# A decoder block on one core: its first block rebuilt with two buffers, alternating batches and early loads

## The chip, the cores and the metric

The kernel runs on one core of one Trainium2 chip. The metric is the device time of one execution in microseconds. A core has a matrix engine (TensorE, PE in the profile, with PEld for its weight loads), a vector engine (VectorE, DVE), an activation engine (ScalarE, ACT), a general engine (GpSimd, POOL) and a synchronisation engine (SyncE, SP) that here issues every DMA. Each engine takes its own instructions strictly in order, and engines meet only at semaphores. All of the kernel's matrix work that is spoken of here is in float32, and each such matmul stands in the trace as two instructions; a transpose stands as one.

## The reference, cut to what matters

The input x has 4 batches of 512 tokens and 512 channels. The part that matters here is a layer norm of x, projections of the normalised rows, and the gates of a gated delta rule:

```python
x = _layernorm(x)                                   # mean and variance over 512 channels
qkv   = einsum('bth,ch->btc', x, W_qkv)             # 16 key, 16 query, 32 value heads of 128
z     = einsum('bth,vh->btv', x, W_z)
b_raw = einsum('bth,nh->btn', x, W_b)               # 32 logits per token
a_raw = einsum('bth,nh->btn', x, W_a)               # 32 logits per token
conv  = silu(sum_j w[:, j] * shifted(qkv, j))       # 4 taps
beta  = sigmoid(b_raw)
decay = exp(-exp(A_log) * softplus(a_raw + dt_bias))
# per head: state = state*decay + k (x) (v - k.state)*beta ; o = q.state
# y = o*silu(z), rms norm, out = y @ W_out, residual
```

After it come a cross attention to a context and a quantised feed-forward layer with gelu. Neither is touched.

## The kernel before, in words

The program has three blocks, each of which all engines leave together: `prepare`, `delta_net` and `cross_and_ffn`.

`prepare` normalises x, transposes it so that channels lie on partitions, computes the 64 gate logits per token, and makes the gates' running sums. A batch is 4 tiles of 128 tokens. In a hardware loop over the batches (`Fori(0, B)` on each engine) DVE takes the statistics of the four tiles (L156, L159), POOL makes the inverse deviations (L194, L197), DVE normalises tile after tile into `xln` (L164), PE transposes each in four pieces into one of two PSUM tiles `ps_t` (L213), ACT copies each to `xts` (L245), SP stores `xts` to a scratch in memory (L140), and PE multiplies all four tiles by the logit weights `wab_sb` (L219), which ACT copies to `raw` (L248). There is one buffer each of `xln`, `xts`, `ps_ab` and the statistics, so tile j of the next batch is normalised only after tile j of this one was transposed, which in turn stands behind the 16 logit matmuls on PE. Then, outside the loop, DVE and ACT turn the logits into log decays `glog` and into beta (L170 to L187), PE multiplies `glog` by tables of ones and zeros (L229, L234), ACT copies the results to `a_since` and `scal` (L261 to L266), and SP stores `a_since` to the scratch `rows_scratch` (L144).

`delta_net` makes 32 passes: 4 batches by 8 groups of 2 key, 2 query and 4 value heads. Its order is written out by hand; PE, DVE, ACT and POOL run a software pipeline in which each pass prepares the keys of the next. Before the first pass SP loads `xt` (L466), the key and query half of the weights (L473), the running sums `since`, four loads that each spread one row over 32 partitions (L463), `nw` (L476), the taps `cw` (L484), and the value half of the weights (L487), `wz_sb`, `wn`, `wout_sb` and `b_xacc`. DVE first clears buffers (L1028 to L1036), and PE and POOL wait for the first four of these (`blank`). Then pass 0 starts: PE projects (L541), ACT and DVE convolve (L823, L1050, L837, L1059), PE transposes the keys (L600), DVE and ACT get their norms, DVE bounds `since` into `E` (L1068), POOL scales it (L1304, L1311), DVE multiplies it with the products of the keys (L1141), and POOL inverts 32 by 32 blocks by elimination (L1328, L1331), on whose result (L1123) the rest of the pass waits.

Of the kernel before, what the change touches and what calls it, by code (L numbers as in the profile page):

```python
# [58 lines left out]
def build(nc, x, ctx, wqkv, wz, wab, convw, dtb, alog, normw, wout, wffn, consts, out):  # L59
# [8 lines left out]
    with ExitStack() as whole:  # L68
        con = whole.enter_context(nc.sbuf_tensor("con", [P, CONST_COLS], F32))
        with ExitStack() as ab:  # L70
            scal = ab.enter_context(nc.sbuf_tensor("scal", [P, KINDS, B * G, NC * HG], F32))
            prepare(nc, x, wab, dtb, alog, consts, xT_dram, rows_dram, con, scal)
            delta_net(nc, x, wqkv, wz, convw, normw, wout, wffn, xT_dram, x1_dram, rows_dram, ffn, con, scal)
        cross_and_ffn(nc, ctx, ffn, x1_dram, con, out)


def prepare(nc, x, wab, dtb, alog, consts, xT_dram, rows_dram, con, scal):

    with ExitStack() as ctx:
# [8 lines left out]
        stats, mv = sb("stats", [P, NC, 6]), sb("mv", [P, NC, 2])  # L88
        vareps, rstd, mhalf = sb("vareps", [P, NC]), sb("rstd", [P, NC]), sb("mhalf", [P, 1])
        xacc = sb("a_x", [P, NT, HID])  # L90
        xln = sb("xln", [P, NC, HID])
        xts = sb("xts", [P, HC, T])
# [3 lines left out]
        ps_ab = ctx.enter_context(nc.psum_tensor("ps_ab", [P, 512], F32))  # L96
# [11 lines left out]

        credited = (s_tr, s_xts, s_raw, s_store, s_ab, s_xln)
        spare = sb("a_spare", [P, len(credited)])  # L110
# [13 lines left out]

        block = ctx.enter_context(nc.Block())

        @block.sync
        def _(sp):
# [17 lines left out]
            sp.wait_ge(s_store, 2 * 16 * B + 1)  # L146

        @block.vector
        def _(dve):
            dve.memset(mhalf[:, :], -0.5).then_inc(s_half, 1)  # L150
            for i, semaphore in enumerate(credited):
                dve.memset(spare[:, i:i + 1], 0.0).then_inc(semaphore, 1)
            with dve.Fori(0, B) as b:
                dve.wait_ge(s_x, (b + 1) * 16)
                for j in range(NC):
                    dve.bn_stats(stats[:, j, :], xacc[:, bass.ds(b * NC + j, 1), :]).then_inc(s_stat, 1)  # L156
                for j in range(NC):
                    wait_apart(dve, s_half, 1, s_stat, b * NC + (j + 1))
                    dve.bn_aggr(mv[:, j, :], stats[:, j, :]).then_inc(s_mv, 1)  # L159
                dve.wait_ge(s_rstd, b + 1)  # L160
                dve.wait_ge(s_mv, b * NC + NC)
                for j in range(NC):
                    dve.wait_ge(s_tr, b * NC + (j + 1))
                    dve.tensor_scalar(xln[:, j, :], xacc[:, bass.ds(b * NC + j, 1), :].rearrange("p a h -> p (a h)"),  # L164
                                      mv[:, j, 0:1], rstd[:, j:j + 1], ALU.subtract, ALU.mult).then_inc(s_xln, 1)
# [24 lines left out]
        def _(pool):  # L190
            pool.wait_ge(s_half, 1)
            with pool.Fori(0, B) as b:
                wait_apart(pool, s_half, 1, s_mv, (b + 1) * NC)
                pool.tensor_scalar(vareps[:, :], mv[:, :, 1], 1e-5, None, ALU.add).then_inc(s_ve, 1)  # L194
                pool.wait_ge(s_ve, b + 1)
                pool.wait_ge(s_xln, b * NC + 1)
                pool.tensor_tensor(rstd[:, :], vareps[:, :], mhalf[:, 0:1].to_broadcast([P, NC]),  # L197
# [3 lines left out]
        def _(pe):  # L201
# [3 lines left out]
            with pe.Fori(0, B) as b:  # L205
                for j in range(NC):
                    pe.wait_ge(s_xln, b * NC + (j + 2))
                    if j >= 2:
                        pe.wait_ge(s_xts, b * NC + j)
                    else:  # L210
                        pe.wait_ge(s_xts, b * NC + 1)
                    for k in range(HC):
                        last = pe.transpose(ps_t[j % 2][:, k * P:(k + 1) * P], xln[:, j, k * P:(k + 1) * P], ident)  # L213
                    last.then_inc(s_tr, 1)
                pe.wait_ge(s_raw, b + 1)
                for j in range(NC):
                    pe.wait_ge(s_xts, b * NC + (j + 2))
                    for k in range(HC):
                        last = pe.matmul(ps_ab[:, j * 64:(j + 1) * 64], xts[:, k, j * P:(j + 1) * P],  # L219
                                         wab_sb[:, k, :], start=(k == 0), stop=(k == HC - 1))  # L220
                last.then_inc(s_ab, 1)

            pe.wait_ge(s_gate, B + 1)
# [13 lines left out]
        def _(act):  # L237
            act.wait_ge(s_w, 48)
            act.activation(nega[:, :], alog_sb[:, :], ACT.Exp).then_inc(s_ea, 1)
            with act.Fori(0, B) as b:  # L240
                act.wait_ge(s_store, b * 16 + 1)
                act.wait_ge(s_ab, b + 1)
                for j in range(NC):
                    act.wait_ge(s_tr, b * NC + (j + 2))
                    act.activation(xts[:, :, j * P:(j + 1) * P],  # L245
# [1782 lines left out]
```

## Time and profile before

| | |
|---|---|
| median of 3 runs | 3569.13 us (3564.77 to 3569.31) |
| the profiled execution's own time | 3564.41 us |
| its span | 3562.4 us |
| first block, 0 to about 88.4 us | PE busy 52.74 us |
| from there to 180 us (start of the passes) | PE busy 64.00 of 91.56 us |
| 180 to 3050 us (the passes) | PE busy 2810.75 of 2870.00 us |
| 3050 us to the end (attention, feed-forward) | PE busy 435.97 of 512.40 us |

PE is busy 94% of the span. The time lies in three stretches: a first block with gaps, the fill of the first pass, and passes in which PE hardly stops. A busy PE can still run at the lower of its two clock levels; the row PEclk shows what share of full speed was granted.

### The profile page before, as it was taken

To read this page: it belongs to the slowest core of one execution; us is meant where nothing else is said; L and a number is where in the kernel's file an instruction comes from. 1 tells how busy PE (TensorE), PEld (TensorE's weight loads), DVE (VectorE), ACT (ScalarE), POOL (GpSimd) and SP (SyncE) were. 2 spreads that over 40 slices of the span, in tenths; PEclk is the share of its full clock that TensorE was granted. 3 is DMA by queue.
4 is the path that set the end of the run, shared out by engine and by line. 5 is a ranking of instruction groups with operands and counts; after the bars stand their busy time and mean duration, and the time that the engine had idled before them with its cause. 6 is when DMAs were issued, how large, how long until landed. Compare 5 with 4: busy or idle time off the path is not lost. (4 is left out here: it accounts for less than half of the span.)

```text
span 3562.4 us, 64354 instructions
## 1 busy us (share of the span) xinstructions
PE 3363.4 (94%) x20112; PEld 2044.4 (57%) x20112; DVE 2284.1 (64%) x4049; ACT 1730.4 (49%) x4472; POOL 1666.9 (47%) x3100
## 2 busy tenths in 40 slices
PE   5699999999999999999999999999999999789997
PEld 4355556566656565565555555555556566455553
DVE  2565666666666666666666666666666666389987
ACT  2344444444444444444444444444444444366664
POOL 0455555464555555555555555555555555112221
PEclk9899999999999999999999999999999999799998
DMA  3422112222211222222222222222222220320000
GB/s 117 134 66 64 54 55 65 66 65 67 86 54 57 60 65 65 66 77 89 65 66 65 66 65 66 77 90 65 66 65 66 66 65 18 105 69 9 12 9 15
DMA packets 120729, 228.45 MB, mean 64 GB/s; under 512 B 56512, under 2 KB 58688, under 8 KB 106176
## 3 DMA queue, kind: packets, MB, share of 16 engines
q1 hardware_dynamic: 120384, 224.15, 20.8%
q8 instruction: 180, 2.95, 0.3%
q14 instruction: 165, 1.35, 0.1%
HBM read 206.28 MB, written 17.84 MB: 63 GB/s over the span
## 5 line engine op out<-in xcount | busy, mean ns | idle before, releaser
L541 PE MATMUL A<-xt,wqkv_sb 128*128 128x512 f32 x2048 | 1012.4, 633 | 21.0 <-DMA cw<-in_convw 14.9
L1050 DVE SCALAR_TENSOR_TENSOR cv<-A,cw,cv 128x511 f32<-128x511 f32 (+2 forms) x768 | 573.6, 747 | 263.8 <-ACT cv L823 245.7
L541 PEld LDWEIGHTS A<-xt,wqkv_sb 128*128 128x128 f32 x2048 | 398.6, 204 | 428.6 <-issue 419.6
L586 PE MATMUL A<-wz_sb,xt 128*128 128x512 f32 x1024 | 470.0, 597 | 10.7 <-issue 10.5
L611 PE MATMUL A<-wout_sb,yT 128*128 128x512 f32 x1024 | 463.8, 595 | 11.1 <-ACT yT L890 11.1
L1331 POOL TENSOR_TENSOR Xs<-Xs,Xd 128x126 f32<-128x126 f32 (+22 forms) x992 | 391.4, 395 | 78.1
L1328 POOL TENSOR_TENSOR Xd<-As,Xs 128x126 f32<-128x126 f32 (+22 forms) x992 | 375.5, 379 | 76.7 <-DVE As L1116 6.3
L1311 POOL TENSOR_TENSOR E<-E,br 128x512 f32<-128x512 f32 x128 | 129.2, 1041 | 510.1 <-DVE br L1080 510.1
L1304 POOL TENSOR_TENSOR E<-E,cur 128x512 f32<-128x512 f32 x128 | 131.4, 1048 | 454.2 <-DVE E L1068 454.2
L837 ACT ACTIVATE th<-cv 128x512 f32<-128x512 f32 x256 | 160.8, 628 | 376.6 <-DVE cv L1050 376.6
L823 ACT ACTIVATE cv<-A,cw 128x512 f32<-128x512 f32 x256 | 174.6, 682 | 342.3 <-PE A L541 342.2
L586 PEld LDWEIGHTS A<-wz_sb,xt 128*128 128x128 f32 x1024 | 189.5, 191 | 219.0 <-issue 217.4
L611 PEld LDWEIGHTS A<-wout_sb,yT 128*128 128x128 f32 x1024 | 187.0, 190 | 204.0 <-issue 185.0
L1160 DVE TENSOR_TENSOR b_xacc<-A,b_xacc 128x512 f32<-128x512 f32 x128 | 88.0, 687 | 251.7 <-PE A L611 251.7
L1317 POOL TENSOR_TENSOR E<-E,con 128x512 f32<-128x512 f32 x128 | 169.7, 1357 | 96.4 <-issue 96.4
L884 ACT ACTIVATE junk<-y 128x128 bf16<-128x128 f32 x512 | 151.8, 297 | 122.6 <-DVE y L1194 74.3
L890 ACT ACTIVATE yT<-A,nws 128x512 f32<-128x512 f32 x128 | 88.0, 688 | 250.1 <-PE A L620 246.5
L1535 PE MATMUL pT<-over,Pb 128*128 128x128 f32 x1024 | 143.0, 283 | 30.5 <-ACT PT L1654 19.6
L844 ACT ACTIVATE zt<-A 128x512 f32<-128x512 f32 x128 | 75.9, 593 | 192.2 <-PE A L586 192.1
L1535 PEld LDWEIGHTS pT<-over,Pb 128*128 128x128 f32 x1024 | 129.8, 193 | 67.4 <-issue 34.5
L1757 POOL TENSOR_TENSOR over<-con,rsum 128x128 f32<-128x128 f32 x128 | 56.7, 449 | 233.9 <-DVE rsum L1816 233.9
L1191 DVE TENSOR_TENSOR y<-O,qs 128x512 f32<-128x512 f32 x96 | 66.1, 688 | 154.4 <-PE O L712 134.7
(189 smaller groups left out, 6346.8 us busy)
## 6 DMA issues: line engine op xcount, KB each, us to landing
wqkv_sb<-in_wqkv SPq DMA_DIRECT2D x64, 1024.0 KB, 7.1
since<-rows_scratch SPq DMA_DIRECT2D x128, 256.0 KB, 7.6
wz_sb<-in_wz SPq DMA_DIRECT2D x32, 1024.0 KB, 7.9
wout_sb<-in_wout SPq DMA_DIRECT2D x32, 1024.0 KB, 6.7
wn<-in_wffn SPq DMA_DIRECT2D x32, 320.0 KB, 3.3
a_x<-in_x SPq DMA_DIRECT2D x4, 1024.0 KB, 5.3
xT_scratch<-xts SPq DMA_DIRECT2D x4, 1024.0 KB, 3.9
xt<-xT_scratch SPq DMA_DIRECT2D x4, 1024.0 KB, 4.9
```

The lines of the kernel that those rows point to most:

```text
L541: last = pe.matmul(slot(kind, m)[:, :], wqkv_sb[:, k, n * P:(n + 1) * P], xt[:, k, :], start=(k == 0), stop=(k == HC - 1))
L586: last = pe.matmul(slot(z_kind(c), c)[:, :], xt[:, k, c * P:(c + 1) * P], wz_sb[:, k, :], start=(k == 0), stop=(k == HC - 1))
L611: last = pe.matmul(slot("out", c)[:, :], yT[:, c % 2, h, :], wout_sb[:, h, :], start=(h == 0), stop=(h == HG - 1))
L823: act.activation(cv[:, n % 4, :], slot(kind, m)[:, :], ACT.Copy, scale=cw[:, par, n, 3:4])\
L837: act.activation(th[:, n % 2, :], cv[:, n % 4, :], ACT.Tanh, scale=0.5)\
L884: act.activation(junk[:, m % 4, :], y[:, c % 2, h, :], ACT.Square, accum_out=ssy[:, c, h:h + 1])\
L1050: ins = dve.scalar_tensor_tensor(o, slot(kind, m)[:, 0:T - j], cw[:, par, n, TAPS - 1 - j:TAPS - j], o, ALU.mult, ALU.add)
L1304: pool.tensor_tensor(E[:, c, :, :], E[:, c, :, :], per_head(cur[:, par, GBLK, c, :]), ALU.subtract)\
L1317: pool.tensor_tensor(E[:, c, :, :], E[:, c, :, :], le, ALU.mult).then_inc(sem("Em"), 1)
L1328: pool.tensor_tensor(product, As[:, j + 1:BLK, j].unsqueeze(2).to_broadcast(shape), Xs[:, j, 0:width].unsqueeze(1).to_broadcast(shape), AL ...
L1331: pool.tensor_tensor(Xs[:, j + 1:BLK, 0:width], Xs[:, j + 1:BLK, 0:width], product, ALU.subtract)\
L1535: last = pe.matmul(pT[:, k * P:(k + 1) * P], Pb[:, u % 4, k * P:(k + 1) * P], over[:, u % 4, :], start=True, stop=True)
```

## The change

The loop over batches is written out on every engine. `stats`, `mv`, `vareps`, `rstd`, `xln`, `xts` and `ps_ab` get two buffers. PE transposes batch 0 at once, and then alternates: one tile of the next batch is transposed, one tile of this batch is multiplied by the logit weights. DVE takes the statistics of batch b+1 before it normalises batch b. Batch 0's transposed rows are written by ACT straight into `xt`, the tile that the second block uses, and are neither stored nor loaded again. The tiles `xt`, `wqkv_sb`, `cw`, `nw` and `since` live through both blocks, and SP loads the first pass's `wqkv_sb`, `cw` and `nw` in the first block, and `since` at its end. PE's wait ahead of the running sums is now for 4 counts of `s_gate` (the four products to `glog`), where it was for the four and the reciprocal after them.

```diff
+            shapes = {"xt": [P, HC, T], "wqkv_sb": [P, HC, QKV * P], "cw": [P, 2, QKV, TAPS], "nw": [P, 1],
+                      "since": [P, NC, HG, P]}
...
+        def rows_of_x(b):
+            return xt[:, :, :] if b == 0 else xts[:, (b - 1) % 2, :, :]
...
         def _(sp):
...
-            with sp.Fori(0, B) as b:
-                sp.wait_ge(s_xts, (b + 1) * NC + 1)
-                sp.dma_start(xT_dram[bass.ds(b, 1)].rearrange("a p n -> (a p) n"),
-                             xts[:, :, :].rearrange("p a n -> p (a n)")).then_inc(s_store, 16)
+            wide = wqkv[0].rearrange("p (k n) -> p k n", k=HC)
+            sp.dma_start(wqkv_sb[:, :, 0:2 * KG * P], wide[:, :, 0:2 * KG * P]).then_inc(arrived["wk_in"], 16)
+            sp.dma_start(cw[:, 0, :, :].rearrange("p a n -> p (a n)"), convw[0]).then_inc(arrived["cw_in"], 16)
+            sp.dma_start(nw[:, :], normw).then_inc(arrived["norm_in"], 16)
+            for b in range(1, B):
+                sp.wait_ge(s_xts, (b + 1) * NC)
+                sp.dma_start(xT_dram[b], rows_of_x(b).rearrange("p a n -> p (a n)")).then_inc(s_store, 16)
+                sp.wait_ge(s_store, 16 * b)
+            sp.dma_start(wqkv_sb[:, :, 2 * KG * P:], wide[:, :, 2 * KG * P:]).then_inc(arrived["wv_in"], 16)
             for b in range(B):
                 sp.wait_ge(s_ec, b + 1)
                 sp.dma_start(rows_dram[:, b * G:(b + 1) * G, :].rearrange("i n (m t) -> (n m) i t", t=P),
                              since[:, b, :].rearrange("p (i t) -> p i t", t=P)).then_inc(s_store, 16)
-            sp.wait_ge(s_store, 2 * 16 * B + 1)
+            sp.wait_ge(s_store, 16 * (2 * B - 1))
+            for k in range(P // BLK):
+                sp.dma_start(first_rows[k * BLK:(k + 1) * BLK, :, :, :].rearrange("p c h t -> p (c h t)"),
+                             rows_dram[k, 0].partition_broadcast(BLK)).then_inc(arrived["since_in"], 16)
...
         def _(dve):
...
+            statistics(0)
+            for b in range(B):
+                if b + 1 < B:
+                    statistics(b + 1)
+                normalised(b)
             dve.wait_ge(s_w, 48)
-            dve.wait_ge(s_raw, B + 1)
-
             for b in range(B):
+                dve.wait_ge(s_raw, b + 1)
                 dve.tensor_tensor(by_group(u, b), logits(b, NVH),
...
         def _(pe):
...
+            for j in range(NC):
+                transposed(0, j)
+            for b in range(B):
                 for j in range(NC):
...
+                    if b + 1 < B:
+                        transposed(b + 1, j)
+                    logit_products(b, j)
+
+            pe.wait_ge(s_gate, B)
...
         def _(act):
...
+            def rows_copied(b):
+                if b == 3:
+                    act.wait_ge(s_ab, 2)
+                    act.wait_ge(s_store, 16)
+                for j in range(NC):
+                    act.wait_ge(s_tr, b * NC + j + 1)
...
+            rows_copied(0)
+            for b in range(B):
+                if b + 1 < B:
+                    rows_copied(b + 1)
                 act.wait_ge(s_ab, b + 1)
```

On PE, in the first block, stands this before. The rows down to the branch (L205) are the end of the loop body, run once for each batch, and the last is the first after the loop; `ps_t` takes the transposes and `ps_ab` the logits.

```order
L207 REGISTER_ALU
L213 MATMUL ps_t<-con,xln 128x128 x4
L215 REGISTER_ALU
L219 MATMUL ps_ab<-wab_sb,xts 128x64 x16
L205 REGISTER_ALU
L205 COMPARE_AND_BRANCH
L229 MATMUL ps_t<-a_tables,glog 128x512 x4
```

And this stands on PE now, from the third tile of batch 0 on, with the buffers' numbers:

```order
L237 MATMUL ps_t0<-con,xln 128x128 x4
L237 MATMUL ps_t1<-con,xln 128x128 x4
L237 MATMUL ps_t0<-con,xln 128x128 x4
L245 MATMUL ps_ab0<-wab_sb,xt 128x64 x4
L237 MATMUL ps_t1<-con,xln 128x128 x4
L245 MATMUL ps_ab0<-wab_sb,xt 128x64 x4
```

The number of transposes and of logit matmuls is the same, 64 each; the logits of a tile now stand between the transposes of two tiles of the next batch, and the 16 logits of the last batch end the row.

On DVE stands now, at the start of the first block (L172 and L175 the statistics, L183 the normalising):

```order
L172 BN_STATS stats<-a_x 128x6 x4
L175 BN_AGGR mv<-stats 128x2 x4
L172 BN_STATS stats<-a_x 128x6 x4
L175 BN_AGGR mv<-stats 128x2 x4
L183 TENSOR_SCALAR xln<-a_x,mv,rstd 128x512 x4
L172 BN_STATS stats<-a_x 128x6 x4
```

The statistics of batch 1 stand ahead of the first normalised tile of batch 0, where before only those of batch 0 did.

On SP, from the stores of the running sums to the load of `wz_sb` in the second block, stood this before:

```order
L144 DMA rows_scratch<-a_since 128x4x128 x4
L79 UNCONDITIONAL_BRANCH
L437 UNCONDITIONAL_BRANCH
L466 DMA xt<-xT_scratch 128x2048
L473 DMA wqkv_sb<-in_wqkv 128x4x512
L463 DMA since<-rows_scratch 32x2048 x4
L476 DMA nw<-in_normw 128x1
L484 DMA cw<-in_convw 128x32
L487 DMA wqkv_sb<-in_wqkv 128x4x512
L490 DMA wz_sb<-in_wz 128x2048
```

and stands this now:

```order
L155 DMA rows_scratch<-a_since 128x4x128 x4
L159 DMA since<-rows_scratch 32x2048 x4
L84 UNCONDITIONAL_BRANCH
L476 UNCONDITIONAL_BRANCH
L524 DMA wz_sb<-in_wz 128x2048
L527 DMA wn<-in_wffn 128x640
```

The four loads of `since` stand ahead of the end of the first block, and nothing that pass 0's first projection needs is left behind it.

## Rows read from the trace of the kernel before

**Rows 1.** The page: busy time by engine, its share of the span, instructions.

```profile
PE 3363.4 (94%) x20112; PEld 2044.4 (57%) x20112; DVE 2284.1 (64%) x4049; ACT 1730.4 (49%) x4472; POOL 1666.9 (47%) x3100
```

**Rows 2.** Timeline, first block: start us, us, engine, line, operation [idle before, releaser].

```profile
15.37 0.55 DVE L164 TENSOR_SCALAR xln<-a_x,mv,rstd 128x512 f32 x1 [1.68 <-POOL rstd L197]
...
16.05 1.11 PE L213 MATMUL ps_t<-con,xln 128*128 128x128 f32 x4 [16.05 <-DVE xln L164]
...
21.32 1.11 PE L213 MATMUL ps_t<-con,xln 128*128 128x128 f32 x4 [0.64 <-DVE xln L164]
...
22.22 6.93 PE L219 MATMUL ps_ab<-wab_sb,xts 128*128 128x64 f32 x32
...
28.94 1.06 PE L213 MATMUL ps_t<-con,xln 128*128 128x128 f32 x4
...
61.53 6.93 PE L219 MATMUL ps_ab<-wab_sb,xts 128*128 128x64 f32 x32
```

**Rows 3.** Timeline, the statistics of batch 0, SP's loads of batches 2 and 3, and the load after them.

```profile
10.93 2.47 DVE L156 BATCH_NORM_STATS2 stats<-a_x 128x6 f32 x4 [9.88 <-DMA a_x<-in_x]
...
16.10 5.60 SPq L135 DMA_DIRECT2D a_x<-in_x  x2
...
26.43 0.34 SPq L137 DMA_DIRECT2D a_tables<-in_consts  x1
```

**Rows 4.** Timeline, from the gates to the end of the first block.

```profile
74.00 0.90 DVE L180 TENSOR_TENSOR glog<-soft,nega 128x128 f32<-128x128 f32 x4
...
75.27 3.35 DVE L187 RECIPROCAL scal<-eb 128x512 f32<-128x512 f32 x1
...
78.68 5.39 PE L229 MATMUL ps_t<-a_tables,glog 128*128 128x512 f32 x8 [10.22 <-DVE scal L187]
...
81.41 3.68 SPq L144 DMA_DIRECT2D rows_scratch<-a_since  x4
...
86.48 1.02 PE L234 MATMUL ps_g<-glog,a_tables 128*128 128x512 f32 x2
...
86.87 1.57 ACT L266 ACTIVATE scal<-ps_g 128x512 f32<-128x512 f32 x3
```

**Rows 5.** SP's waits: engine, line, waited for: us in total, times, longest.

```profile
SPq L79 <- DMA rows_scratch<-a_since: 2.0, 1, 2.0
```

**Rows 6.** Timeline, from the start of the second block to the first convolution.

```profile
89.16 0.91 DVE L1028 MEMSET T<- 128x1024 f32 x1 [10.53 <-PEq L79]
...
90.00 2.12 SPq L463 DMA_DIRECT2D since<-rows_scratch  x4
...
92.16 0.06 DVE L1031 MEMSET b_mhalf<- 128x1 f32 x1
...
102.02 2.36 DVE L1068 TENSOR_TENSOR E<-since,cur 128x1024 f32<-128x1024 f32 x2 [9.66 <-DMA since<-rows_scratch]
...
102.40 8.80 PE L541 MATMUL A<-xt,wqkv_sb 128*128 128x512 f32 x16 [14.90 <-DMA cw<-in_convw]
...
107.80 0.69 ACT L823 ACTIVATE cv<-A,cw 128x512 f32<-128x512 f32 x1 [18.71 <-PE A L541]
```

**Rows 7.** Timeline, the elimination's end and what waited for it.

```profile
161.17 1.08 DVE L1123 STREAM_TRANSPOSE Ad<-Xs 128x512 f32<-128x512 f32 x1 [5.45 <-POOL Xs L1331]
```

**Rows 8.** Timeline, PE in pass 0: the matmuls at its loop's start, and four transposes.

```profile
137.33 6.67 PE L586 MATMUL A<-wz_sb,xt 128*128 128x512 f32 x8 [7.06 <-issue]
...
157.58 0.60 PE L600 MATMUL A<-con,vT 128*128 128x128 f32 x4
```

**Rows 9.** Stretches: us, PE busy (instructions), PEclk, DMA share, GB/s; the last with all five engines.

```profile
92.00:92.50 0.50, 0.00 (x0) 0.66 1.04 442
...
105.50:106.00 0.50, 0.50 (x2) 0.69 1.13 431
...
133.00:133.50 0.50, 0.00 (x0) 0.62 0.00 0
...
180.00:3050.00 2870.00, 2810.75 (x17018) 1713.10 (x17017) 1802.02 (x2987) 1379.66 (x3735) 1516.92 (x2819) 0.96 0.22 65
```

More of the change, by code:

```diff
@@ L150, in _, with statistics, normalised @@
             dve.memset(mhalf[:, :], -0.5).then_inc(s_half, 1)
[L151 to L154, printed above, removed]
+            def statistics(b):
+                dve.wait_ge(s_x, 16 * (b + 1))
+                if b >= 2:
+                    dve.wait_ge(s_xln, (b - 1) * NC)
+                    dve.wait_ge(s_rstd, b - 1)
                 for j in range(NC):
-                    dve.bn_stats(stats[:, j, :], xacc[:, bass.ds(b * NC + j, 1), :]).then_inc(s_stat, 1)
+                    dve.bn_stats(stats[:, b % 2, j, :], xacc[:, b * NC + j, :]).then_inc(s_stat, 1)
                 for j in range(NC):
-                    wait_apart(dve, s_half, 1, s_stat, b * NC + (j + 1))
-                    dve.bn_aggr(mv[:, j, :], stats[:, j, :]).then_inc(s_mv, 1)
+                    dve.wait_ge(s_stat, b * NC + j + 1)
+                    dve.bn_aggr(mv[:, b % 2, j, :], stats[:, b % 2, j, :]).then_inc(s_mv, 1)
+            def normalised(b):
                 dve.wait_ge(s_rstd, b + 1)
-                dve.wait_ge(s_mv, b * NC + NC)
+                dve.wait_ge(s_mv, (b + 1) * NC)
                 for j in range(NC):
-                    dve.wait_ge(s_tr, b * NC + (j + 1))
-                    dve.tensor_scalar(xln[:, j, :], xacc[:, bass.ds(b * NC + j, 1), :].rearrange("p a h -> p (a h)"),
-                                      mv[:, j, 0:1], rstd[:, j:j + 1], ALU.subtract, ALU.mult).then_inc(s_xln, 1)
+                    if b >= 2:
+                        dve.wait_ge(s_tr, (b - 2) * NC + j + 1)
+                    dve.tensor_scalar(xln[:, b % 2, j, :], xacc[:, b * NC + j, :], mv[:, b % 2, j, 0:1],
+                                      rstd[:, b % 2, j:j + 1], ALU.subtract, ALU.mult).then_inc(s_xln, 1)
+            statistics(0)
[3 more added lines that the diff above has]
+                normalised(b)
             dve.wait_ge(s_w, 48)
-            dve.wait_ge(s_raw, B + 1)
             for b in range(B):
+                dve.wait_ge(s_raw, b + 1)
                 dve.tensor_tensor(by_group(u, b), logits(b, NVH),
@@ L204, in _, with transposed, logit_products @@
             ident = con[:, C_ID * P:(C_ID + 1) * P]
-            with pe.Fori(0, B) as b:
-                for j in range(NC):
[L207 to L223, printed above, removed]
+            def transposed(b, j):
+                m = b * NC + j
+                pe.wait_ge(s_xln, m + 1)
+                if m >= 2:
+                    pe.wait_ge(s_xts, m - 1)
+                for k in range(HC):
+                    last = pe.transpose(ps_t[j % 2][:, k * P:(k + 1) * P], xln[:, b % 2, j, k * P:(k + 1) * P], ident)
+                last.then_inc(s_tr, 1)
+            def logit_products(b, j):
+                if j == 0 and b >= 2:
+                    pe.wait_ge(s_raw, b - 1)
+                pe.wait_ge(s_xts, b * NC + j + 1)
+                for k in range(HC):
+                    last = pe.matmul(ps_ab[b % 2][:, j * 64:(j + 1) * 64], rows_of_x(b)[:, k, j * P:(j + 1) * P],
+                                     wab_sb[:, k, :], start=(k == 0), stop=(k == HC - 1))
+                if j == NC - 1:
+                    last.then_inc(s_ab, 1)
+            for j in range(NC):
+                transposed(0, j)
+            for b in range(B):
+                for j in range(NC):
+                    if b + 1 < B:
+                        transposed(b + 1, j)
+                    logit_products(b, j)
+            pe.wait_ge(s_gate, B)
             pe.wait_ge(s_con, 32)
@@ L305, in sb @@
             return ctx.enter_context(nc.sbuf_tensor(name, shape, dt))
-        sems = {}
+        sems = dict(arrived)
         def sem(name):
@@ L314, in delta_net @@
         xacc = sb("b_xacc", [P, NC, HID])
-        wqkv_sb = sb("wqkv_sb", [P, HC, QKV * P])
+        xt, wqkv_sb, cw, nw, since = (kept[n] for n in ("xt", "wqkv_sb", "cw", "nw", "since"))
         wz_sb = sb("wz_sb", [P, HC, HG * P])
         wout_sb = sb("wout_sb", [P, HG, HID])
-        cw = sb("cw", [P, 2, QKV, TAPS])
-        nw, nws = sb("nw", [P, 1]), sb("nws", [P, 1])
-        xt = sb("xt", [P, HC, T])
+        nws = sb("nws", [P, 1])
         half, mhalf = sb("b_half", [P, 1]), sb("b_mhalf", [P, 1])
@@ L334, in delta_net @@
         br2, br2e = sb("br2", [P, 2, NC, HG]), sb("br2e", [P, 2, NC, HG])
-        since = sb("since", [P, NC, HG, P])
         E = sb("E", [P, NC, HG, P])
```

76 lines of the change are left out of this document (34 added, 42 removed).

## The prediction

> **What bounds the kernel now.** I read the page first. PE is busy 94% of the span [rows 1], so a change pays only where PE waits, and it is made in a stretch where PE does. The stretches put 2870 of 3562 us into the passes, with PE busy 2811 us [rows 9]; nothing there is edited. So I read the timeline of the first 180 us for what ends each of PE's waits.
>
> In the first block one batch on PE is four transposed tiles, then 16 logit matmuls. The reader is to see the pitch: a tile takes 1.11 us alone, the next group starts 0.90 us after the fourth tile did (21.32 to 22.22), and 16 logits take 6.72 us (22.22 to 28.94) [rows 2]. Nothing overlaps them, and between tiles PE waits 0.64 us for `xln`. From the first tile (16.05) to the last logit (61.53 + 6.93 = 68.46) lie 52.4 us, of which 4 x (4 x 0.90 + 6.72) = 41.3 us are work and 11.1 us waits.
>
> Then PE waits 10.22 us for the gates and is released at 78.68 by the reciprocal, which ends at 78.62; its actual input `glog` is ready at 74.90 [rows 4]. Then comes the change of blocks: PE ends at 87.5 (86.48 + 1.02) [rows 4] and starts again at 102.40, released by the load of the taps, while DVE waits for `since` until 102.02 [rows 6]. From there pass 0 is a chain: ACT's first copy at 107.80, the keys, their norms, POOL's elimination, on which DVE waits until 161.17 [rows 6, 7]. It starts from PE's first projection; nothing in it has a time of its own.
>
> **The first block.** The change starts worse: DVE now has the statistics of batch 1 ahead of the first normalised tile. Batch 1 is in memory at 16.10, when SP issues the next load [rows 3]. Statistics of a batch took from 10.93 to 15.37 - 1.68 = 13.69, so 2.8 us [rows 2, 3]; they end at 18.9, and PE gets its first tile 0.68 us later (15.37 to 16.05 before), at 19.6 instead of 16.05. It transposes batch 0 until 23.2. DVE waits for batch 2 (16.10 + 5.60 - 0.37 = 21.3, the start of the last load), does its statistics until 24.1, and PE has batch 1's first tile at 24.8, a wait of 1.6 us. From here every input is early: batch 3 is in memory at 26.43 [rows 3], DVE needs 2.8 us of statistics and four tiles of 0.55 us for a batch against PE's 10.3, and before, a whole round through DVE, PE and ACT cost PE only 0.64 us a tile. What is left for PE is 12 tiles x 0.90 = 10.8 and 16 x 1.68 (a quarter of 6.72) = 26.9 us, in all 37.7: it ends at 62.5, 62.7 with the 0.2 us by which the last matmul outlasts the pitch. Gain: 68.46 - 62.7 = **5.8 us**. Bounds: 4 if each of the 28 alternations costs 0.06 us, 7 if DVE does not wait for batch 2 as long. The order's new cost (3.5 us) is in the sum. The three loads now issued inside the block I put at nothing: SP issues them behind that of `a_tables`, by about 29 (four such loads took 2.12 us [rows 6]), and has its first store of x only at about 34; if it were late, ACT would want the buffer for batch 3 at 45.
>
> **The gates.** PE no longer waits for the reciprocal: 78.68 - 74.95 = 3.7 us. The reciprocal still ends (78.62) before the gates' last copy (86.87 + 1.57 = 88.44) [rows 4], so nothing is late in its place. Three of the four additions of `dtb` no longer stand behind the last logits, but ACT's four exponentials still do, beside them; I put this at 0.1. Gain: **3.8 us**, bounds 3 and 4.5.
>
> **The change of blocks**, in times of before. The last store of sums is issued by 81.41 + 3.68 = 85.1 and in memory at 87.1 (SP waits 2.0) [rows 4, 5]. SP used to leave then; ACT left last, at 88.44. Now SP first issues four loads, 2.12 us [rows 6], and leaves at 89.2, which makes the block 0.8 us longer. DVE then clears its buffers, as before from 0.7 us after the last leaves until 92.22, 3.8 us in all, and that is what PE waits for: 93.0. The weights and taps are long there. PE started at 102.40, so: **9.4 us**. The loads of `since` must be there before DVE's first convolution, less 2.36 us: 108.5 (107.80 + 0.69) - 9.4 - 2.4 = 96.7. They were issued by 92.12 and waited for until 102.02, with the loads of weights around them, 9.9 us; now they are issued by 89.2, ahead of all of those. I take 5 us of landing, half of that time (bounds 2.0, as the stores [rows 5], and 9.9). At 9.9 DVE starts 2.4 us late and the gain is 7.0. `wz_sb`, issued next, has more than 20 us of room.
>
> **PE's clock.** The granted clock (high 2.4 GHz, low 1.2) falls to the lower level at 92.3, after PE had stopped at 87.5, and rises at 105.8, 3.4 us after PE had started; it falls again at 133.1, after a stop at 130.3 (137.33 - 7.06) [rows 8, 9]. Durations tell more than that row, which reads 1.00 until 92: four transposes took 1.11 us in the first block and 0.60 in pass 0 [rows 2, 8], and the eight instructions at 78.68 took 5.39 us [rows 4], near the 6.67 of the eight that ran low at 137.33 [rows 8]. So the first block ran at 1.2 GHz, and each later start did for some microseconds. The idle time that is left, 87.5 to 93.0, is still longer than the one at 130.3, so I take it that pass 0 starts low as before. The start at 137.33 was low through all its 6.67 us, the one at 102.40 for 3.4; now the starts at the gates and at pass 0 may be like either, which costs half the difference, up to 1.6 us each. I take half of that, **1.5 us** for both. The Trainium skill (TensorE: Matmul & The Clock Gate, "HAM oscillation — how this bites in real kernels") says that a wait between matmuls long enough makes the next ones cold; by this rule a change that shortens such a wait enough would start warm and save 1.7 us more at pass 0 (half of 3.4). The trace has it fall after a shorter one.
>
> **The sum:** 5.8 + 3.8 + 9.4 - 1.5 = 17.5 us. Against the profiled execution, 3564.4, that is 3546.9. The three timed runs lie at 3564.8, 3569.1 and 3569.3, their median 4.7 above the profile; I take the middle of the two, **3549 us**. A difference under 0.2% (7 us) is what a measurement of this kernel can't tell from none.
>
> **The rivals.** (a) The loads of `since` land late, the 9.9 us of before: gain about 15, 3552. For it: DMA is fuller just then, since `wz_sb` and the others follow at once. Against: they are issued behind them.
>
> (b) The clock rises in the first block, because its matmuls now follow without a stop. For it: the higher level needs only denser work, and the waits of 11.1 us are gone. The transposes and logits from 24.8 on would take about half, 19 us, end near 44, and the gain is 18 us more: 3531. Against: a group of logits ran 6.93 us without a stop, the last as the first [rows 2], and the tiles after them still took 0.90. The Trainium skill (same page, "Part 4: PE-mode transpose") says that the clock gate does not count a transpose as the other matmuls; by that rule the mixture is no warmer than the logits alone, and this rival falls.
>
> (c) The gain does not arrive, within 0.2%: the change removes waits of PE that pass 0 waits out again. For it: pass 0 is bound by POOL's elimination. Against: that chain starts from PE's first projection. It would take 11 us of new waits, 3562.
>
> (d) Slower: the passes lose to the clock. It is granted at 0.96 in them [rows 9], a low share of 0.08 or 230 us, 7.2 us in each of 32 passes. Those low stretches follow where short matmuls and stops fall, and a shift of the passes moves them. To be slower by 7 us in spite of 17.5 gained, each pass must lose 0.8 us, so 1.6 us more at the low level, a fifth more: 3572 and up from there. Against: 32 passes meet the clock at ever other places, so a shift should average out.
>
> **Chances.** The forecast, gain 15 to 20: 0.66, with 3543 to 3555 by which level the runs fall on. (a) 0.14; (b) 0.09; (c) 0.06; (d) 0.05. Faster by over 0.2%: 0.66 + 0.14 + 0.09 = 0.89, of which I give 0.01 away to (c): 0.88, same 0.07, slower 0.05. Range 3540 to 3558: it holds the forecast and (a), and leaves out (b), (d) and most of (c).
>
> **What would show it.** First tile on PE at 19.6, a wait of 1.6 us after batch 0, then no wait until 62.7. The first 128x512 matmul 6.4 us after the last logits, where it was 10.2, released by `glog`. SP's four loads inside the first block and a barrier about 4 us after the last store is issued; PE's first projection released by DVE's clears, 83 us after the start or a little less (102.40 - 5.8 - 3.8 - 9.4 = 83.4); DVE's first bound of `since` ended before ACT's copy. Elimination done 18 us earlier, near 143, and the passes as long as before. Wrong would make it: transposes of 0.60 us in the first block (b), DVE waiting for `since` past the convolution (a), or PEclk under 0.95 in the passes (d).

## The result: 36 us faster, twice the forecast

The changed kernel takes 3532.71 us in the median of four runs (3530.19 to 3535.59), the kernel before 3568.79 (3564.77 to 3569.31): a ratio of 0.9901, interval 0.9889 to 0.9912. The forecast was 3549, range 3540 to 3558; the sign and three of four terms came out, the size did not. The profiled execution of the changed kernel took 3532.26 us with a span of 3530.5, 32 us less than the profiled one of before. The timed runs moved by 36, because the profiled one of before was 4.4 us below its median.

The timeline of the changed kernel, first block, in the columns of [rows 2]:

```profile
19.57 3.52 PE L237 MATMUL ps_t<-con,xln 128*128 128x128 f32 x16 [19.57 <-DVE xln L183]
...
24.62 0.66 PE L237 MATMUL ps_t<-con,xln 128*128 128x128 f32 x4 [1.52 <-DVE xln L183]
...
26.68 1.81 PE L245 MATMUL ps_ab<-wab_sb,xt 128*128 128x64 f32 x8
...
34.00 0.61 PE L237 MATMUL ps_t<-con,xln 128*128 128x128 f32 x4
34.44 1.00 PE L245 MATMUL ps_ab<-wab_sb,xts 128*128 128x64 f32 x8
...
40.86 4.58 PE L245 MATMUL ps_ab<-wab_sb,xts 128*128 128x64 f32 x40
```

Against [rows 2] the reader is to see two things. The starts are as worked out: first tile at 19.57 (forecast 19.6), a wait of 1.52 us (1.6), batch 1's first tile at 24.62 (24.8). The durations are not: from about 30 on, four transposes take 0.61 us and not 1.11, the eight instructions of a tile's logits 1.00 and not 1.81, and the last twenty logits 4.58 us. The logits end at 45.44 where 62.7 was forecast and 68.46 stood before.

The granted clock in stretches of the same kernel, PE alone (us, PE busy (instructions), PEclk, DMA share, GB/s):

```profile
26.50:29.00 2.50, 2.50 (x14) 0.50 0.39 98
30.00:46.00 16.00, 15.44 (x143) 1.00 0.63 252
47.00:51.50 4.50, 0.00 (x0) 0.50 0.63 231
```

It was low from 26.1 to 29.5, then high until 46.6. For the times ahead of 26.1 durations have to tell, as in [rows 8]: at 24.62 four transposes took 0.66, so it had risen during batch 0's sixteen, and it fell at 26.1, behind the wait of 1.52 us and 1.5 us of further work.

The gates, the change of blocks and the start of pass 0, against [rows 4, 6, 7]:

```profile
51.63 6.26 PE L264 MATMUL ps_t<-a_tables,glog 128*128 128x512 f32 x8 [6.19 <-DVE glog L204]
51.95 3.35 DVE L211 RECIPROCAL scal<-eb 128x512 f32<-128x512 f32 x1
...
60.30 1.02 PE L269 MATMUL ps_g<-glog,a_tables 128*128 128x512 f32 x2
...
60.90 1.73 SPq L159 DMA_DIRECT2D since<-rows_scratch  x4
...
63.31 0.91 DVE L1062 MEMSET T<- 128x1024 f32 x1 [8.02 <-PEq L84]
...
66.31 0.06 DVE L1064 MEMSET b_half<- 128x1 f32 x1
...
66.47 9.10 PE L575 MATMUL A<-xt,wqkv_sb 128*128 128x512 f32 x16 [5.15 <-DVE b_mhalf L1065]
...
68.08 2.36 DVE L1102 TENSOR_TENSOR E<-since,cur 128x1024 f32<-128x1024 f32 x2 [1.57 <-DMA since<-rows_scratch]
...
72.17 0.69 ACT L857 ACTIVATE cv<-A,cw 128x512 f32<-128x512 f32 x1 [8.92 <-PE A L575]
...
125.49 1.05 DVE L1157 STREAM_TRANSPOSE Ad<-Xs 128x512 f32<-128x512 f32 x1 [6.84 <-POOL Xs L1365]
```

The account, at the landmarks:

| | before | after | gain | forecast |
|---|---|---|---|---|
| last logits end | 68.46 | 45.44 | 23.0 | 5.8 |
| PE's wait for the gates | 10.22 | 6.19 | 4.0 | 3.8 |
| gates on PE | 8.82 | 9.69 | -0.9 | -0.75 |
| PE's wait for pass 0 | 14.90 | 5.15 | 9.75 | 9.4 |
| pass 0, first projection to the elimination's end | 58.77 | 59.02 | -0.25 | -0.75 |
| sum, at the elimination's end | 161.17 | 125.49 | 35.7 | 17.5 |

Behind it, 32 of the 36 us are left at the end of these two profiled executions. The next elimination ends 86.3 us later before and 90.3 after; from there on the two kernels keep their distance within about 1 us, 31.7 us at the start and 32.2 at the last elimination. The 4 us are the clock again: it was low for 10.2 us of that interval after (two stretches, shown first below), and for none of it before.

```profile
129.00:131.50 2.50, 2.50 (x4) 0.50 0.00 0
139.50:144.50 5.00, 4.84 (x77) 0.50 0.14 56
180.00:3050.00 2870.00, 2805.21 (x16936) 0.96 0.22 65
```

### The profile page after: what moved, and what is told of

It reads as the page before. It is cut to its first block and busy times, and to the rows that moved or that the text cites. A ratio compares the mean times of both kernels' runs of the same rounds, so it can differ in the third digit from the quotient of the medians.

```text
span 3530.5 us, 64152 instructions
## 1 busy us (share of the span) xinstructions
PE 3346.1 (95%) x20082; PEld 2030.5 (58%) x20112; DVE 2284.9 (65%) x4043; ACT 1731.6 (49%) x4472; POOL 1668.7 (47%) x3100
## 5 line engine op out<-in xcount | busy, mean ns | idle before, releaser
L1569 PE MATMUL pT<-over,Pb 128*128 128x128 f32 x1024 | 143.0, 283 | 30.5 <-ACT PT L1688 19.6
```

Source lines behind the costliest of these rows:

```text
L1569: last = pe.matmul(pT[:, k * P:(k + 1) * P], Pb[:, u % 4, k * P:(k + 1) * P], over[:, u % 4, :], start=True, stop=True)
```

## Experiments

Two questions were open: what raised the clock in the first block, and what each of the other parts is worth. Theory A: batch 0's sixteen transposes without a stop raise it, and once high it stays. Rival B or C: the alternation raises it by itself. Times are medians of four runs (ten for e3); the kernel before lay at 3569.6 to 3570.5 beside them.

**e1, by batch.** PE transposes four tiles, then multiplies four.

```diff
             for b in range(B):
-                for j in range(NC):
-                    if b + 1 < B:
-                        transposed(b + 1, j)
-                    logit_products(b, j)
+                if b + 1 < B:
+                    for j in range(NC):
+                        transposed(b + 1, j)
+                for j in range(NC):
+                    logit_products(b, j)
```

> The changed kernel, but PE transposes all four tiles of the next batch and then multiplies all four of this one, instead of alternating tile by tile; nothing waits more. Theory A (the clock rose in the first block because of batch 0's sixteen transposes without a stop, and mixed or narrow work then keeps it high): it rises at about 23 us as in the changed kernel, groups of logits take about 1.8 to 3.5 us instead of 6.93, logits end near 45, time within 2 us of the changed kernel. Rival B (it is the alternation that raises it and keeps it): it falls in each group of logits, the logits end between 55 and 62, and the time is 8 to 17 us above the changed kernel.

Measured: 3533.53 us (3532.42 to 3534.86), the changed kernel's time. Its timeline:

```profile
24.93 1.11 PE L237 MATMUL ps_t<-con,xln 128*128 128x128 f32 x8 [1.48 <-DVE xln L183]
...
27.83 6.93 PE L245 MATMUL ps_ab<-wab_sb,xt 128*128 128x64 f32 x32
34.55 3.32 PE L237 MATMUL ps_t<-con,xln 128*128 128x128 f32 x16
37.70 3.68 PE L245 MATMUL ps_ab<-wab_sb,xts 128*128 128x64 f32 x32
```

This is the clearest piece of the study. Sixteen logits without a stop ran low to the last, 6.93 us, as in the kernel before; the sixteen transposes behind them began low and ended high (the granted clock rose at 36.9); and the next sixteen logits took 3.68 us. So here a run of transposes raised the clock, and a run of these narrow logits neither raised it nor brought it down. Logits ended at 50.9 rather than 45.4 and the first elimination at 129.9 rather than 125.5; the next interval, 86.2 us and not 90.3, made up for it. The Trainium skill (TensorE: Matmul & The Clock Gate, "Part 4: PE-mode transpose") says that the full clock does not engage for transposes, which do not count as busy work in the same way. Here the granted clock rose 2.4 us into a run of them, and the measurement decides.

**e2, by tile.** No run of more than two tiles: the logits stand one tile behind the transposes. ACT's row moves with it (not shown): it copies a batch's logits ahead of the next batch's rows.

```diff
-            for j in range(NC):
-                transposed(0, j)
-            for b in range(B):
-                for j in range(NC):
-                    if b + 1 < B:
-                        transposed(b + 1, j)
-                    logit_products(b, j)
+            transposed(0, 0)
+            for m in range(NT):
+                if m + 1 < NT:
+                    transposed(*divmod(m + 1, NC))
+                logit_products(*divmod(m, NC))
```

> The changed kernel, but the logits stand one tile behind the transposes, in batch 0 too, so that there is no run of sixteen transposes. Theory A (that run raised the clock): it stays low as in the kernel before, PE needs 0.90 us a tile and 1.68 us for its logits, the logits end near 61, time about 15 us above the changed kernel. Rival B (any work in which transposes and logits alternate without waits raises it): it rises within the first alternations, the logits end at 43 to 46, time within 2 us of the changed kernel or 1 to 2 below.

Measured: 3546.18, 3547.56, 3547.05 and once 3533.33; the profiled one is the first of these. In it every group of the first block was low:

```profile
30.07 1.06 PE L237 MATMUL ps_t<-con,xln 128*128 128x128 f32 x4
...
57.02 3.51 PE L245 MATMUL ps_ab<-wab_sb,xts 128*128 128x64 f32 x16
...
66.73 3.78 PE L262 MATMUL ps_t<-a_tables,glog 128*128 128x512 f32 x4 [6.19 <-DVE glog L204]
```

Logits end at 60.5. This is the first block that the prediction had described (62.7), and its time, 3546 to 3548, is the forecast of 3549. So the clock level in that block accounts for the missing 14 to 17 us. But one run in four was 14 us faster with the same code, so the order does not fix the level, and Theory A is not proved by it.

**e3, a warm start for the kernel before.**

```diff
+            for i in range(9):
+                pe.matmul(ps_g[3][:, :], ident, con[:, 0:512], start=True, stop=True)
             pe.wait_ge(s_w, 48)
```

> The kernel before with nine 128x512 matmuls of constants put into PE's idle time ahead of the first transpose (results unused). If the level at which the loop starts is what matters and its work keeps it: four transposes take about 0.6 us, sixteen logits 3.5 instead of 6.93, the logits end near 50 instead of 68.5, about 18 us faster than before (ratio 0.995). If the waits in the loop let the clock fall and its work does not raise it again: only the first batch gains, 1 to 4 us, ratio 0.999 to 1.000. It tells whether the new schedule was needed for the clock or only a start.

Measured: 3568.69 us, ratio 1.0001 (0.9992 to 1.0011).

```profile
4.08 9.95 PE L205 MATMUL ps_g<-con 128*128 128x512 f32 x18 [4.08 <-DMA con<-in_consts]
16.29 0.65 PE L215 MATMUL ps_t<-con,xln 128*128 128x128 f32 x4 [2.26 <-DVE xln L164]
17.58 0.66 PE L215 MATMUL ps_t<-con,xln 128*128 128x128 f32 x4 [0.64 <-DVE xln L164]
18.88 1.11 PE L215 MATMUL ps_t<-con,xln 128*128 128x128 f32 x4 [0.64 <-DVE xln L164]
20.63 1.11 PE L215 MATMUL ps_t<-con,xln 128*128 128x128 f32 x4 [0.64 <-DVE xln L164]
21.54 6.93 PE L221 MATMUL ps_ab<-wab_sb,xts 128*128 128x64 f32 x32
```

Two tiles ran high, then the clock fell between the waits of 0.64 us and stayed low through the loop. The old schedule could not keep a high clock; for it a warm start alone is worth nothing.

**e4, a warm start for the changed kernel.** As e3, with thirteen matmuls, ahead of the first tile.

> The changed kernel with thirteen 128x512 matmuls of constants put into PE's idle time ahead of the first transpose. The first transposes then run at the high level, and wait for DVE at 0.47 us a tile. Theory A: the low stretch at 26.3 to 29.7 may go, the most it can give is 1.7 us and batch 1's first tile is still at 24.6; but the wait before it grows from 1.5 to about 3 us and may bring the clock down, at a cost of up to 1.7 us. Forecast: within 2 us of the changed kernel. If the clock stayed low for the mixture after a fall, it would be 10 us or more slower.

Measured: 3519.75 us (3516.13 to 3528.92), 13 us under the changed kernel, which neither theory expected. It is not the first block: that was worse. PE stood for 2.55 us between the fillers and batch 0's first tile and for 0.34 us after its second; the clock fell there, at 20.9, and came back only at 38.0, so the logits ended at 50.3. The gain is in the passes: between the first and the last elimination lie 2838.7 us, in the changed kernel 2854.3. Of the 31 intervals between its eliminations five took 88.6 to 89.9 us and have no low stretch; the others, but for the first, took 91.4 to 93.0 and have one of 6.8 us each. Why some passes of this kernel escape was not found.

**e5, the wait for the reciprocal put back.**

```diff
-            pe.wait_ge(s_gate, B)
+            pe.wait_ge(s_gate, B + 1)
```

> The changed kernel with PE's wait ahead of the running sums put back to five counts, so for the reciprocal too. Theory: the first 128x512 matmul comes at the reciprocal's end, 3.7 us later than in the changed kernel (51.6 to about 55.3), and everything after it with it: time 3 to 4 us above the changed kernel, give or take the 2 us by which the passes differ from run to run. Rival: the later start is hidden behind SP's stores and loads of the running sums: within 1 us.

Measured: 3533.27 us (3529.71 to 3539.06), no difference in the median. The profile shows the wait itself:

```profile
27.96 1.81 PE L245 MATMUL ps_ab<-wab_sb,xt 128*128 128x64 f32 x8
...
37.77 1.13 PE L245 MATMUL ps_ab<-wab_sb,xts 128*128 128x64 f32 x8
...
60.09 6.29 PE L264 MATMUL ps_t<-a_tables,glog 128*128 128x512 f32 x8 [9.91 <-DVE scal L211]
```

9.91 us instead of 6.19: the term of 3.7 is right where it stands. Nor is it hidden behind SP in this profile: the first elimination ends at 134.0, 8.5 us after the changed kernel's, of which 4.7 had arisen by the last logits and 3.7 are the wait. The median can't show it: the four runs spread over 9 us, and in this one, the slowest, the logits ran low until 38 and ended at 50.2. In this profile the sixteen transposes of batch 0 had run (19.33 to 23.1) and the first tile after them was low all the same, 1.12 us; the alternation raised the clock 13 us later. That speaks against Theory A. The order up to here is the changed kernel's own, so its rise at 29.5 is not given either: with the same order it came at 29 in one profile (e6), at 38 in this one and at 45 in another (e10).

**e6, the first loads back in the second block.** The loads of the weights, taps, norm weights and running sums of pass 0 are issued where they were, in their old order; batch 0's rows still go straight to `xt`.

```diff
-            sp.dma_start(wqkv_sb[:, :, 0:2 * KG * P], wide[:, :, 0:2 * KG * P]).then_inc(arrived["wk_in"], 16)
-            sp.dma_start(cw[:, 0, :, :].rearrange("p a n -> p (a n)"), convw[0]).then_inc(arrived["cw_in"], 16)
...
+            sp.dma_start(columns(0, 2 * KG), from_columns(0, 0, 2 * KG)).then_inc(sem("wk_in"), 16)
+            rows_of_gates(0)
+            sp.dma_start(nw[:, :], normw).then_inc(sem("norm_in"), 16)
+            sp.dma_start(cw[:, 0, :, :].rearrange("p a n -> p (a n)"), convw[0]).then_inc(sem("cw_in"), 16)
```

> The changed kernel with the first pass's key, query and value weights, taps, norm weights and running sums loaded at the start of the second block again, in the order of before (batch 0's rows still go straight to their tile). Theory: PE's first projection again waits for the taps, 9 us later after the first block's end than in the changed kernel (14 instead of 5.2 us), since nothing else of that stretch changed; time 7 to 10 us above the changed kernel. Rival: without the load of the rows of x, and with the taps' wait for it gone, the loads land 3 to 4 us sooner than before, and it costs only 4 to 6 us.

Measured: 3537.21 us (3531.36 to 3539.52), 4.5 above the changed kernel.

```profile
73.07 9.03 PE L572 MATMUL A<-xt,wqkv_sb 128*128 128x512 f32 x16 [12.01 <-DMA cw<-in_convw]
```

PE waits 12.01 us, 6.9 more than the changed kernel's 5.15 and 2.9 less than the 14.90 of before. So of the 9.75 us of this term, 6.9 belong to the early loads; the other 2.9 are put down, by difference, to batch 0's rows no longer making the way through memory, with the other loads behind them. In the profiles 6.5 us of the 6.9 are left at the first elimination and 4.7 at the end. The expectation of 9 was too high for this edit, the rival's 4 to 6 a little low.

**e7, statistics in the old order.** DVE normalises batch b before the statistics of b+1.

> The changed kernel, but DVE normalises batch b before it takes the statistics of batch b+1, as before. Batch 0's transposes start at 16.0 instead of 19.6 and run for 3.5 us without a stop, so by theory A the clock rises at about 20 as well; batch 1's first tile comes at about 22.2 (statistics 17.3 to 20.1, roots until 21.5) instead of 24.6, so the logits end about 2 us earlier, if the clock then stays high. Rival: the wait between the two, now 2.7 us and not 1.5, brings it down and the alternation does not raise it: logits end near 60, time 10 to 15 us above the changed kernel.

Measured: 3527.79 us (3525.76 to 3533.43). The first tile came at 15.88, batch 1's at 21.85 (22.2 expected). The longer wait between the two did bring the clock down, as the rival said, but the alternation raised it again, which the rival denied: it was low from 22.2 to 32.4 and the logits ended at 45.9, half a microsecond later than in the changed kernel: 3.7 us of earlier start and 10 us at the low level against 3.4 there nearly cancel, so the order's own worth stands behind the clock's. The lower median has another place: in this profile, like that of before, the interval after the first elimination takes 86.3 us.

**e8, fillers in three idle stretches.** e4, and six matmuls before the gates, four at the start of the second block.

> The changed kernel with matmuls of constants in three of PE's idle stretches (results unused): thirteen ahead of the first transpose, six between the last logits and the gates, four at the start of the second block. Theory: the second and third keep the clock high into the gates and the first projections, which saves half of the 5 us and of the 3.7 us that these ran low, 4 us in all, against the kernel with the first stretch filled alone; what that one gained in the passes (it was 13 us below the changed kernel while its first block ended 5 us later) tells by itself whether it comes again. If the fillers outlast the gates' inputs, 1 to 3 us are lost.

Measured: 3529.56 us (3529.14 to 3534.21). The first block ran high until 38.3, with groups as short as in the changed kernel's second half, and then met a new wait:

```profile
36.85 0.61 PE L239 MATMUL ps_t<-con,xln 128*128 128x128 f32 x4
...
39.67 0.63 PE L239 MATMUL ps_t<-con,xln 128*128 128x128 f32 x4 [1.37 <-ACT xts L286]
...
42.10 8.63 PE L247 MATMUL ps_ab<-wab_sb,xts 128*128 128x64 f32 x40
```

ACT waited 2.8 us for the store of batch 1's rows before it could reuse their buffer; the clock fell after it (at 40.7) and the last twenty logits took 8.63 us instead of 4.58. The second and third fillers did what was expected of them: with the logits ending as late as in e4 (50.7 and 50.3), the first elimination ended 3.4 us earlier. What e4 had won in the passes did not come again.

**e9, by tile without the wait.** e2, but ACT copies a batch's logits after two tiles of the next, so PE does not wait for ACT's copy at each batch.

> The order by tile of e2 (no run of sixteen transposes), with one difference: ACT copies a batch's logits after the first two tiles of the next batch, so PE no longer waits 0.2 to 0.3 us for ACT once in every batch. Theory A (the run of sixteen transposes is needed): as e2, logits end near 60, most runs 3546. Theory C (the alternation raises the clock by itself once the groups fall favourably, and e2's profile showed an unlucky, repeating position): it rises in most runs, logits end between 43 and 55, median between 3530 and 3542.

Measured: 3529.07 us, all four runs between 3527.82 and 3529.35. The same two groups as in e2, and how it goes on:

```profile
30.28 1.06 PE L237 MATMUL ps_t<-con,xln 128*128 128x128 f32 x4
31.14 1.81 PE L245 MATMUL ps_ab<-wab_sb,xts 128*128 128x64 f32 x8
...
38.50 1.04 PE L245 MATMUL ps_ab<-wab_sb,xts 128*128 128x64 f32 x8
39.37 0.61 PE L237 MATMUL ps_t<-con,xln 128*128 128x128 f32 x4
```

In e2 the logits behind the transposes of 30.07 started at 31.24, here 0.86 us after them. Without this stop of some 0.3 us in a batch, and still without any long run of transposes, the clock rose at about 38.6, and no run stayed at e2's time. Theory A falls: the run of transposes is not needed. The alternation without a stop raised the clock in every profile that met it low, but at very different times: at about 29 (e6), 29.5 (the changed kernel), 32.4 (e7), 38 (e4, e5), 38.6 (e9) and in e10 only at 45. That the stop is what kept e2 low rests on four runs of each, three against none.

**e10, two edits in the passes.**

```diff
                 lower_32(it)
-                sums(it)
                 products(it, par, "qk", 1)
+                at(pe, "O_read", it, NC, 0)
+                pe.matmul(pO, ident, con[:, 0:512], start=True, stop=True)
+                sums(it)
                 merge_32(it)
```

> The changed kernel with two edits in PE's row of a pass: the second product of keys and queries stands ahead of the one-column sums, not behind them, and one 128x512 matmul of constants (result unused) stands between. In nearly every pass the profiles show the low clock for 6.8 us, from the point where short 32x32 and one-column matmuls had followed each other; passes take about 92.2 us with it and 88.7 without. If the two edits hold the clock, 31 passes give 31 x (3.5 - 0.9) = 80 us: 3450. If the clock falls just the same, the filler costs 0.86 us in each of 32 passes: 3560. If it falls in some: between.

In the changed kernel such a place looks like this; the clock fell at 230.9, behind the 32x32 and one-column matmuls, and the same eight instructions took 3.60 us before it and 5.73 after:

```profile
221.14 3.60 PE L575 MATMUL A<-xt,wqkv_sb 128*128 128x512 f32 x8
...
225.99 1.20 PE L666 MATMUL L<-Ad,NTm 32*32 32x32 f32 x64
227.12 1.95 PE L589 MATMUL A<-con,sq 128*128 128x1 f32 x16
...
233.60 5.73 PE L575 MATMUL A<-xt,wqkv_sb 128*128 128x512 f32 x8
```

Measured: 3493.77 us (3483.46 to 3495.20), ratio to before 0.9776 (0.9760 to 0.9792). The granted clock in the passes was 0.96 in the changed kernel (above) and is now 0.98:

```profile
180.00:3050.00 2870.00, 2802.15 (x17146) 0.98 0.23 68
```

More than two thirds of the low time between the first and the last elimination is gone, 61 us instead of 215: 13 of the 31 intervals have no low stretch and took 88.6 to 90.0 us; the others have one of 3.4 us where it was 6.8, and took up to 91.9. The expectation of 80 us assumed that the clock held in all; 39 came, between the two cases named, and this is the fastest kernel of the study.

**e11, fillers, and a third buffer of rows.** e8, with `xts` in three buffers, so that batch 3 waits for no store, and two matmuls of constants behind batch 0's transposes.

> e8 with a third buffer of batch rows, so ACT does not wait for a store before batch 3's copies (PE waited 1.4 us for that in e8 once its work ran fast), and with two matmuls of constants behind batch 0's transposes. Theory: the clock is high from before batch 1 to pass 0, logits end at 43 to 44.5 instead of 50.5 in e8, first projection near 64, 2 us before the changed kernel's 66.5; time 3522 to 3530, as the passes fall. If the clock falls between batch 0 and 1 nonetheless, logits end near 50 and it is no better than e8.

Measured: 3527.29 us (3525.09 to 3528.07).

```profile
24.78 0.66 PE L239 MATMUL ps_t<-con,xln 128*128 128x128 f32 x4 [0.89 <-DVE xln L183]
...
39.46 4.58 PE L247 MATMUL ps_ab<-wab_sb,xts 128*128 128x64 f32 x40
...
50.23 3.80 PE L270 MATMUL ps_t<-a_tables,glog 128*128 128x512 f32 x8 [0.99 <-DVE glog L204]
...
62.76 7.03 PE L580 MATMUL A<-xt,wqkv_sb 128*128 128x512 f32 x16
```

Everything up to the first projection now runs high: logits end at 44.0, the gates' first eight instructions take 3.80 and not 6.26, pass 0's first sixteen 7.03 and not 9.10. It starts pass 0 at 62.76, 3.7 us before the changed kernel, and is 5.4 us faster with a spread of 3. The clock's share of the first block is under control; what is left there is waiting.

**e12, e11 and e10 together.**

> e11 and e10 together. If e10's edits hold the clock in the passes: the sum of both gains, 3440 to 3450, below both kernels of the comparison. If they do not: e11 plus 27 us.

Measured: 3503.53 us (3493.37 to 3512.31): better than both kernels of the comparison, but 10 us worse than e10 alone. Its first projection is at 62.84, where that of e10's profile was at 74.98; it lost all of this and more in the passes, of which seven had 6.8 us low again. Neither case expected came, 3440 to 3450 if the clock held in the passes or 3554 if it did not; the two measured gains together would have made 3488. Two gains that hang on where the clock falls do not add.

## Why the prediction was wrong

- **The first block: the starts right, the term mis-sized.** First tile, wait and batch 1's tile came within 0.2 us. The step that failed is the term "12 tiles x 0.90 ... and 16 x 1.68": these pitches hold at the low clock, and the prediction took it that the block stays there. The clock rose, and from 30 us on a tile took 0.44 us and its logits 0.84 (34.00 to 34.44 to 35.28). Gain 23.0 instead of 5.8; e2, where the clock stayed low, gave the forecast's own time.
- **Rival (b)** had this case, with an end near 44 and 3531 us (measured 45.4 and 3532.7), and a chance of 0.09. What spoke against it there was the group of logits that ran 6.93 us without a rise. That was true of logits alone, and e1 shows it again; it said nothing of work in which transposes fill a third of the time. [rows 2] had no such stretch: between the tiles of a batch PE had stopped for 0.64 us each time. What the rival named as its reason, that the work now follows without a stop, is in line with e9 against e2. That the clock rose is shown; why it rises at 29 us in one run and at 45 in another, with the same order, stays open. The trace of before could not decide it, and a case that it could not decide deserved more than 0.09 and a range that reached it. The Trainium skill's rule on transposes (the section named at e1) had helped to put it aside.
- **The gates**, 3.8 forecast, 4.0 measured; e5 shows the wait alone, 3.7. Right.
- **The change of blocks**, 9.4 and 9.75. SP's loads of `since` cost the block's end 0.3, not the 0.8 worked out: DVE's first clear came 1.66 us after PE's last matmul before (87.50 to 89.16) and 1.99 after (61.32 to 63.31). That is enough for the 0.35 by which the term came out larger. Their landing took 68.08 - 62.63 = 5.45 us after the last issue for 5 taken, and DVE was done with `E` (70.44) before ACT's first copy (72.17). Rival (a) did not happen. e6 splits the term, 6.9 for the loads and 2.9 for the rows of x.
- **The clock at the two starts**, 1.5 taken, 0.9 + 0.25 measured. That pass 0 would start low after the shorter wait was right: it was low from 63.6 to 70.5. The reasons given for it do not hold as written. The idle time of 87.5 to 93.0 is not longer than the one at 130.3, which is 7.06 us; it is longer than the 2.8 us of that one after which the clock fell. And the start at 137.33 was low to 143.4, not through all its 6.67 us.
- **The passes** were to average out, "32 passes meet the clock at ever other places". They do not: in each of the 30 intervals after the first of the changed kernel the clock falls at nearly the same place, 14.5 to 15.9 us behind the elimination's end, for 6.8 us, and in the kernel before too (14.8 to 15.9). So the shift cost nothing in them, though not for the reason given. Rival (d) was near in the size of these stretches (7.2 us a pass taken) and wrong about the shift adding to them. Only the first interval differed, 86.3 us before and 90.3 after, and took 4 us back between these two executions. It is not the change alone that decides it: e1, e7 and e9 have 86.2 to 86.3 as well, e3, a variant of the kernel before, has 90.2. The medians lie 36.1 us apart, near the 35.7 of the table; that before's median runs had the longer interval would explain it, but they left no trace.

## What to carry to other kernels

Ask of each stretch of matmuls at which clock level it runs, by the duration of one, before its work is priced: closing the small waits of a slow stretch can give twice what the waits were worth (23 us for 11), or no more than the waits (e2). When the trace of before has no stretch like the new one, the other level is not a footnote but a second case, and the range should hold it. And a term can be right to a tenth of a microsecond at its place (e5) and still be invisible in the time, when a later clock decision is worth more.

## What the runs showed of the hardware

- The level depends on what is matmulled and not only on whether PE is busy: sixteen 128x64 logits in a row never raised it (6.93 us, low throughout, in the kernel before, e1 and e3), but they did not bring it down once it was high (3.68 us in e1, 4.58 us for twenty in the changed kernel). A run of sixteen transposes raised it in e1 (at 36.9) and in the changed kernel, but not in e5.
- Small stops seem to matter: with some 0.3 us of waiting in a batch three of four runs kept the time of a low first block (e2), without it none of four did (e9). That is few runs, and why just this stop should matter was not tried further.
- In the passes the fall follows a row of 32x32 and one-column matmuls. Reordering one product and adding a filler of 0.86 us took away 154 of 215 us of low time and 39 us of the whole (e10). Which of the two edits does it, and why e4 lost less in the passes without either, stays open.
- The profile's row of the granted clock reads 1.00 ahead of its first change, also where durations show the low level (before until 82, e2 until 60).
